# ViT tower on one core: fewer warming products, another first load, residual adds on GpSimd, last products on VectorE, and new instruction lists

## The chip, the cores and the metric

One Trainium2 chip, one of its cores. The metric is the device time in microseconds (us) of one execution of the program. The kernel before is given as the median of three runs. The profile is of one more execution.

## What is computed

Sixteen images of 3 x 96 x 96 are cut into 36 patches each: 576 tokens of width 256. A token embedding is followed by two layers with residuals; every stage takes the layer norm of the running sum `h`.

```python
h = tok(x, W)                                   # [16, 36, 768] @ [768, 256]
h = h + attn0(layernorm(h))                     # 16 heads of 16, latent keys and values, causal
h = h + ffn0(layernorm(h))                      # int8 fake-quantised product, 256 x 256
h = h + attn1(layernorm(h))                     # 16 heads of 64, one shared key/value head, rope, causal
h = h + ffn1(layernorm(h))                      # gate/up/silu/down, 256-1024-256, block fp4 fake quantisation
```

In `ffn1` inputs, weights and the hidden activations are rounded to fp4 in blocks of 16 with a scale per block.

## The kernel before, in words

The 576 tokens are five row tiles (four of 128, the last of 64); attention works in four groups of four images. Each engine runs one flat list of steps, written out by hand: `PE_ORDER`, `ACT_ORDER`, `DVE_ORDER`, `POOL_ORDER` (lines 137 to 173). A step is a name and a tile or group number; what it does stands in the engine's block, and it waits on semaphores for what it needs. An engine never looks past the step it stands at, so the lists set the order of all work.

- The input `emb` has six chunks of 128 partitions by 832 columns (576 of tokens, 256 of weights), 3,328 bytes per partition. Chunk k has its semaphore `d_emb[k]`. SyncE loads partitions 0 to 63 of every chunk (L400), ScalarE partitions 64 to 127 (L488). Behind them SyncE's queue carries, in this order, the small constants (L401), `w_a` (L402), the gate weights (L403), `w_o0_rhs` (L404) and the rest. The step `embed` (L1018, L1024) adds chunk after chunk; `embed.0` does tiles 0 to 2 together.
- ScalarE waits for the constants, casts five of them to bf16 (L493 to L499), then copies the embedded tiles from PSUM to `h` (L524).
- `st0`: statistics of tile i on VectorE (L739 to L742), GpSimd's `rstd` (L428). `nm0`: normalised tile on VectorE (L816). `xn0`: its transpose on TensorE (L946).
- `rhsT`: VectorE's maxima over the int8 weights (L733 to L735). `wmax`, `wmaxT`, `wmaxB`, `wscale`: the scale of one fp4 weight matrix; `wmax` reads 2048 columns on VectorE (L691), `wmaxT` and `wmaxB` each go to TensorE and back to VectorE (L786, L789).
- `shift0`, `prob0`: softmax on VectorE (L768, L770, L775 to L777); `pT0`: transposes of the probabilities (L1109).
- `st2`: VectorE scales the int8 product into `y0` (L840), adds it to `h` (L843), and takes the statistics (L739). GpSimd then makes `rstd` and `neg_mr` (L432 to L437) and ScalarE normalises (`nm2`, L539).
- `q1`: queries of layer 1, eight matmuls of 512 columns in fp32 per tile (L982). GpSimd adds the two halves of the rotation (L470).
- The end, for each tile: `xn3` (L946) transposes the rounded input, `gate` (L982) makes gate and up, `hidden` (L905 and block scales, L704 to L715) makes the hidden tile on VectorE, GpSimd multiplies it by the block's factor (L476), ScalarE's `hhalf` (L656) and VectorE's `fp4` (L724, L725) round it, GpSimd multiplies it by the block's scale (L482), TensorE's `hidT` (L1252) transposes it, `down` (L953) multiplies, and VectorE adds into `h` (L919). SyncE stores it (L414). `ln3` on VectorE rounds the input; its last pass takes tiles 3 and 4 together (L708 to L725, L883, L888).
- PSUM results go through a ring of four banks. A product waits until the bank's last user, four jobs earlier, has been read.
- `WARM` gives, for a step, a number of products of zeros with 72 columns, which `keep_warm` (L971) issues on TensorE just before that step. They first wait for the next ring bank. There are 17 such places with 395 products: 90 at the start, 130 in eleven places between `xn0.1` and `ctx1.3`, and 60, 8, 35, 60 and 20 at the end.

```python
def keep_warm(step, i):
    count = WARM.get((step, i), 0)
    if count and begun[0] >= RING:
        wait_taken(pe, *JOBS[begun[0] - RING][0:2])
    for _ in range(count):
        pe.matmul(ring[begun[0] % RING][:, 0:72], warm_b[:, :], warm_b[:, 0:72], start=True, stop=True)
```

## Time and profile before

| what | value |
|---|---|
| median of 3 runs | 183.41 us (183.16 to 183.51) |
| the profiled execution, its own time | 183.05 us |
| its span, first to last instruction | 181.2 us |
| mean granted TensorE clock | 0.971 |
| TensorE matmul busy | 156.5 us (86%), 2242 instructions |
| VectorE busy | 137.5 us (76%) |
| ScalarE busy | 100.2 us (55%) |
| GpSimd busy | 75.7 us (42%) |

Busy is the time in which at least one instruction of the engine ran. Matmuls overlap in the pipeline, so a mean duration of one is longer than the step from one to the next. An engine's idle time costs something only where another engine then waits for it.

### The profile page before, as it was taken

The page shows a single profiled execution, that of the slowest core. Times are in us where ns is not written, and L with a number is a line of the kernel's source. Part 1 is how long each engine was busy: PE and PEld are TensorE (multiplying, and loading weights), DVE is VectorE, ACT ScalarE, POOL GpSimd, SP SyncE. Part 2 cuts the span into 40 slices and gives each one's busy share as a digit, 9 for nine tenths or more (in the row PEclk, how much of TensorE's full clock was granted, in tenths as well). Part 3 has the DMA queues.
Part 4 walks back from the last instruction along what each step waited for, and adds up shares of the span by engine and source line. Part 5 has one row for each costly group of instructions (what it writes and reads, how often), then busy time and mean ns, then how long its engine had stood idle before and what let it go on. Part 6 is the DMA issues. An engine that isn't in the chain of part 4 may idle for free.

```text
span 181.2 us, 5372 instructions
## 1 busy us (share of the span) xinstructions
PE 156.5 (86%) x2242; PEld 112.8 (62%) x2242; DVE 137.5 (76%) x319; ACT 100.2 (55%) x225; POOL 75.7 (42%) x93
## 2 busy tenths in 40 slices
...
DMA packets 3224, 10.47 MB, mean 58 GB/s; under 512 B 704, under 2 KB 1408, under 8 KB 2560
## 3 DMA queue, kind: packets, MB, share of 16 engines
...
q10 hardware_dynamic: 768, 1.28, 2.7%
...
q14 instruction: 6, 0.05, 0.1%
...
## 4 chain that ended last, share of the span: by engine, by line
PE 57%; DVE 22%; ACT 6%; DMA 5%; issue 5%; SPq 2%; POOL 1%; DVEq 0%; ACTq 0%
PE ring L962 10%; PE ring L982 9%; PE ring L953 7%; DMA cst<-in_constants 5%; PE ring L971 4%; PE ring L1218 3%; PE S L1188 3%; PE ring L1234 3%; PE ring L1172 3%; DVE blk_w L691 2%; PE ring L1223 2%; DVE area_b L905 2%; ACT area_b L506 2%; SPq L400 2%; PE ring L946 2%
## 5 line engine op out<-in xcount | busy, mean ns | idle before, releaser
L971 PE MATMUL ring<-warm_b 128*128 128x72 bf16 x395 | 18.5, 213 | 5.8 <-DVE h L919 1.6
L971 PEld LDWEIGHTS ring<-warm_b 128*128 128x128 bf16 x395 | 16.5, 109 | 8.2 <-DVE h L919 1.9
L739 DVE BATCH_NORM_STATS2 st<-h 128x6 f32<-128x256 f32 x20 | 8.5, 426 | 14.8 <-ACT h L524 14.3
L506 ACT ACTIVATE area_d<-ring 100x288 f32<-100x288 f32 (+2 forms) x32 | 11.7, 409 | 12.8 <-PE ring L1223 10.1
L962 PE MATMUL ring<-w_o_s,area_c 128*128 128x256 f32 (+1 forms) x96 | 16.7, 348 | 0.4 <-issue 0.4
L982 PE MATMUL ring<-w_b_s,xnT 128*128 128x512 f32 (+1 forms) x40 | 16.6, 602 | 0.2 <-ACT xnT L506 0.2
L455 POOL TENSOR_TENSOR wraw<-wraw,blk_w 128x1024 f32<-128x1024 f32 x6 | 11.5, 1933 | 10.2 <-DVE blk_w L803 10.2
L962 PEld LDWEIGHTS ring<-w_o_s,area_c 128*128 128x128 f32 (+1 forms) x96 | 13.6, 173 | 2.8 <-issue 1.3
L465 POOL TENSOR_TENSOR wq<-w_magic,blk_w 128x1024 bf16<-128x1024 bf16 x6 | 11.6, 1927 | 7.9 <-DVE w_magic L725 7.9
L432 POOL TENSOR_SCALAR ve<-mv 128x1 f32<-128x1 f32 x15 | 3.5, 230 | 27.0 <-DVE mv L744 26.5
L482 POOL TENSOR_TENSOR wq<-wq,blk_h 128x1024 bf16<-128x1024 bf16 (+1 forms) x5 | 8.9, 1777 | 13.3 <-DVE wq L725 13.3
L476 POOL TENSOR_TENSOR area_b<-area_b,blk_h 128x1024 f32<-128x1024 f32 (+1 forms) x5 | 8.9, 1773 | 11.3 <-DVE blk_h L712 11.3
L470 POOL TENSOR_TENSOR rope<-rope 128x512 f32<-128x512 f32 x9 | 11.3, 1269 | 2.5 <-DVE rope L762 2.5
L539 ACT ACTIVATE xn<-h,neg_mr,rstd 128x256 f32<-128x256 f32 x15 | 9.0, 598 | 5.8 <-POOL neg_mr L437 5.8
L1018 PE MATMUL S<-area_a 128*128 128x256 f32 x48 | 11.1, 389 | 0.5 <-DMA area_a<-in_emb 0.5
L506 ACT ACTIVATE area_c<-ring 128x288 f32<-128x288 f32 (+1 forms) x22 | 8.1, 436 | 5.4 <-PE ring L953 2.6
L982 PEld LDWEIGHTS ring<-w_b_s,xnT 128*128 128x128 f32 (+1 forms) x40 | 6.3, 179 | 7.2 <-issue 7.2
L428 POOL TENSOR_TENSOR rstd<-ve,mhalf 128x1 f32<-128x1 f32 x5 | 3.0, 592 | 18.6 <-DVE ve L742 18.5
L1018 PEld LDWEIGHTS S<-area_a 128*128 128x128 f32 x48 | 9.2, 196 | 2.1 <-DMA area_a<-in_emb 0.9
L768 DVE TENSOR_REDUCE mx<-S 128x20 f32<-128x720 f32 (+1 forms) x8 | 6.9, 868 | 4.3 <-PE S L1188 3.6
L434 POOL TENSOR_TENSOR rstd<-ve,mhalf 128x1 f32<-128x1 f32 x15 | 8.8, 588 | 1.2
L506 ACT ACTIVATE area_b<-ring,deq 128x512 f32<-128x512 f32 x9 | 6.0, 685 | 5.5 <-PE ring L982 5.3
...
## 6 DMA issues: line engine op xcount, KB each, us to landing
...
```

The lines of the kernel that those rows point to most:

```text
L455: pool.tensor_tensor(y, y, blk_w[:, 4, u * 64:(u + 1) * 64].unsqueeze(2).broadcast_to([P, 64, BLK]), ALU.mult).then_inc(wmuled, 1)
L465: pool.tensor_tensor(v, z, blk_w[:, 1, u * 64:(u + 1) * 64].unsqueeze(2).broadcast_to([P, 64, BLK]), ALU.mult).then_inc(wquant, 1)
L470: pool.tensor_tensor(rope[:, 2 * u, :], rope[:, 2 * u, :], rope[:, 2 * u + 1, :], ALU.add).then_inc(rope_sum, 1)
L476: pool.tensor_tensor(v, v, blk_h[:, i % 2, 4, 0:nb].unsqueeze(2).broadcast_to([P, nb, BLK]), ALU.mult).then_inc(hscaled, 1)
L482: pool.tensor_tensor(v, v, blk_h[:, i % 2, 1, 0:nb].unsqueeze(2).broadcast_to([P, nb, BLK]), ALU.mult).then_inc(hidq, 1)
L506: last = act.activation(o, a, f, scale=s)
L539: act.activation(xn[:, i, :], h[:, i, :], ACT.Identity, bias=neg_mr[:, i:i + 1], scale=rstd[:, i:i + 1]).then_inc(xn_ready[n], 1)
L953: last = pe.matmul(b[0:r, 0:n], lhs(c), rhs_of(c), start=(c == 0), stop=(c == chunks - 1))
L962: last = pe.matmul(b[k * r:(k + 1) * r, 0:n], lhs(c), w[:, c, k * n:(k + 1) * n], start=(c == 0), stop=(c == chunks - 1))
L971: pe.matmul(ring[begun[0] % RING][:, 0:72], warm_b[:, :], warm_b[:, 0:72], start=True, stop=True)
L982: last = pe.matmul(b[p0:p0 + r, :], src[:, c, t * P:t * P + r], w[:, c, half * 512:(half + 1) * 512], start=(c == 0), stop=(c == DC - 1))
L1018: last = pe.matmul(S[:, t, 0:DIM], emb_s[:, k, t * P:(t + 1) * P], emb_s[:, k, N:EMB], start=(k == 0), stop=(k == KC - 1))
```

## The change

- **First load.** Chunk 0 is cut by columns: the first 416 on SyncE's queue, the other 416 on ScalarE's, with all 128 partitions. Chunks 1, 3, 5 are loaded whole by SyncE, chunks 2, 4 whole by ScalarE.
- **Warming products.** Three places are left: 80 at the start, 195 before `xn3.3`, 155 before `hidT.3`; 430 in all. The eleven places in the middle are gone.
- **Residual.** The add of `y0` to `h` moves from VectorE (L843) to a new GpSimd step `add2`; VectorE's statistics become a step of their own, `bn2`, that waits for it. `y0` is written again only when the add two tiles before is done.
- **Last products.** The multiplication of `hidden.4` and those of `fp4.3` and `fp4.4` move from GpSimd to VectorE.
- **Lists.** All four lists are new.

```diff
 WARM = {
-    ("start", 0): 90, ("xn0", 1): 13, ("ckv", 0): 7, ("wmaxB", 1): 12, ("out0", 1): 9, ("out0", 2): 11,
-    ("wmaxT", 2): 9, ("ffn0", 2): 21, ("gate", 0): 9, ("out1", 2): 12, ("pT1", 3): 9, ("ctx1", 3): 10,
-    ("xn3", 3): 60, ("gate", 3): 8, ("down", 1): 35, ("hidT", 3): 60, ("hidT", 4): 20,
+    ("start", 0): 80, ("xn3", 3): 195, ("hidT", 3): 155,
 }
...
         @block.sync
-            for k in range(KC):
-                sp.dma_start(emb_s[0:P // 2, k, :], emb[k, 0:P // 2]).then_inc(d_emb[k], 16)
+            half = (N + DIM) // 2
+            sp.dma_start(emb_s[:, 0, 0:half], emb[0, :, 0:half]).then_inc(d_emb[0], 16)
+            for k in range(1, KC, 2):
+                sp.dma_start(emb_s[:, k, :], emb[k]).then_inc(d_emb[k], 16)
...
         @block.gpsimd
+                elif step == "add2":
+                    r = rows(i)
+                    wait_taken(pool, "ffn0", i)
+                    pool.tensor_tensor(h[0:r, i, :], h[0:r, i, :], y0[0:r, i % 2, :], ALU.add).then_inc(h_ready, 1)
...
         @block.scalar
-            for k in range(KC):
-                act.dma_start(emb_s[P // 2:P, k, :], emb[k, P // 2:P]).then_inc(d_emb[k], 16)
+            half = (N + DIM) // 2
+            act.dma_start(emb_s[:, 0, half:], emb[0, :, half:]).then_inc(d_emb[0], 16)
+            for k in range(2, KC, 2):
+                act.dma_start(emb_s[:, k, :], emb[k]).then_inc(d_emb[k], 16)
...
         @block.vector
                 elif step == "st2":
+                    if i >= 2:
+                        dve.wait_ge(h_ready, i - 1)
                     y = y0[0:r, i % 2, :]
                     dve.scalar_tensor_tensor(out=y, in0=bank("ffn0", i)[0:r, 0:DIM], scalar=am[0:r, 1, i:i + 1],
                                              in1=rsB[0:r, :], op0=ALU.mult, op1=ALU.mult).then_inc(took["ffn0"], 1)
-                    wait_taken(dve, "ffn0", i)
-                    yield (dve.tensor_tensor(h[0:r, i, :], h[0:r, i, :], y, ALU.add))
+                elif step == "bn2":
+                    dve.wait_ge(h_ready, i + 1)
                     yield from statistics(2, i)
...
+                        yield (yield from block_scales(b[:, 0, :], b, UP_S / DOWN_Y / 6.0))
+                        v = hid[:, i % 2, 0:n * 512].rearrange("p (b k) -> p b k", k=BLK)
+                        dve.tensor_tensor(v, v, b[:, 4, :].unsqueeze(2).broadcast_to([P, n * 512 // BLK, BLK]), ALU.mult).then_inc(hscaled_late, 1)
...
+                    if i < 3:
+                        (yield from and_clip(v)).then_inc(hround, 1)
+                    else:
+                        yield (yield from and_clip(v))
+                        v = v.rearrange("p (b k) -> p b k", k=BLK)
+                        dve.tensor_tensor(v, v, blk_h[:, i % 2, 1, 0:nb].unsqueeze(2).broadcast_to([P, nb, BLK]), ALU.mult).then_inc(hidq_late, 1)
...
         @block.tensor
-                            pe.wait_ge(d_emb[k], 32)
+                            pe.wait_ge(d_emb[k], 32 if k == 0 else 16)
```

ScalarE's `hhalf.4` waits for `hscaled_late`, TensorE's `hidT.3` and `hidT.4` for `hidq_late`. Line numbers after the change are higher by 11 to 28 in the engines' blocks.

What the new lists do is shown in three places.

VectorE at the start, from the first normalised tile on. `L816` (`L827` after) is `nm0`, `rs<-w_o_rhs_s` is `rhsT`, `blk_w<-wraw` is `wmax.0`. Before:

```order
L816 TENSOR_SCALAR xn<-h,mv,rstd 128x256
L691 TENSOR_REDUCE blk_w<-wraw 128x128
L693 TENSOR_REDUCE wmax<-blk_w 128x1
L816 TENSOR_SCALAR xn<-h,mv,rstd 128x256 x2
L739 BN_STATS st<-h 128x6
```

After:

```order
L827 TENSOR_SCALAR xn<-h,mv,rstd 128x256
L744 TENSOR_REDUCE rs<-w_o_rhs_s 128x2
L745 TENSOR_SCALAR rs<-rs 128x2
L746 RECIPROCAL rs<-rs 128x2
L827 TENSOR_SCALAR xn<-h,mv,rstd 128x256 x2
L750 BN_STATS st<-h 128x6
```

The reduction of the gate weights left the place between the normalised tiles 0 and 1; it now stands behind the statistics of tile 4. The int8 maxima took its place.

TensorE at the end, from `hidT.0` to the last `hidT`. `warm_b` is a warming product, `down_T,hid_T` is `down`, `wq_0` and `wq_1` are the rounded hidden tiles. Before:

```order
L1252 MATMUL ring<-ident_b,wq_0 128x128 x8
L971 MATMUL ring<-warm_b 128x72 x60
L946 MATMUL ring<-ident_b,xq 128x128 x2
...
L1252 MATMUL ring<-ident_b,wq_1 128x128 x8
L953 MATMUL ring<-down_T,hid_T 128x256 x8
L1252 MATMUL ring<-ident_b,wq_0 128x128 x8
L971 MATMUL ring<-warm_b 128x72 x35
L953 MATMUL ring<-down_T,hid_T 128x256 x16
L971 MATMUL ring<-warm_b 128x72 x60
L1252 MATMUL ring<-ident_b,wq_1 128x128 x8
```

After:

```order
L1280 MATMUL ring<-ident_b,wq_0 128x128 x8
L978 MATMUL ring<-down_T,hid_T 128x256 x8
L996 MATMUL ring<-warm_b 128x72 x195
L971 MATMUL ring<-ident_b,xq 128x128 x2
...
L1280 MATMUL ring<-ident_b,wq_1 128x128 x8
L978 MATMUL ring<-down_T,hid_T 128x256 x8
L1007 MATMUL ring<-gate_T,xqT 64x512 x4
L1007 MATMUL ring<-up_T,xqT 64x512 x4
L1280 MATMUL ring<-ident_b,wq_0 128x128 x8
L996 MATMUL ring<-warm_b 128x72 x155
L1280 MATMUL ring<-ident_b,wq_1 128x128 x8
```

`down.0` moved ahead of `xn3.3` and `down.1` ahead of `gate.4`; `down.2` moved behind `hidT.3`.

VectorE at the very end, from the last block scales on. `area_b<-area_b,blk_h` is the product of `hidden.4`, `wq<-wq,blk_h` that of `fp4`. Before:

```order
L712 RECIPROCAL blk_h<-blk_h 128x32
L724 TENSOR_SCALAR wq_1<-wq_1 128x1024
L725 TENSOR_SCALAR wq_1<-wq_1 128x1024
L919 SCALAR_TENSOR_TENSOR h<-ring,deq,h 128x256
L724 TENSOR_SCALAR wq_0<-wq_0 128x512
L725 TENSOR_SCALAR wq_0<-wq_0 128x512
```

After:

```order
L723 RECIPROCAL blk_h<-blk_h 128x32
L931 TENSOR_TENSOR area_b<-area_b,blk_h 128x512
L735 TENSOR_SCALAR wq_1<-wq_1 128x1024
L736 TENSOR_SCALAR wq_1<-wq_1 128x1024
L941 TENSOR_TENSOR wq_1<-wq_1,blk_h 128x1024
L735 TENSOR_SCALAR wq_0<-wq_0 128x512
L736 TENSOR_SCALAR wq_0<-wq_0 128x512
L941 TENSOR_TENSOR wq_0<-wq_0,blk_h 128x512
```

Three products joined the list, and the add of `down.0` left it.

## Rows read from the trace of the kernel before

**Rows 1.** By stage: length; busy PE, PEld, DVE, ACT, POOL; clock; DMA share, GB/s
```profile
18.00:60.00 42.00, 37.12 (x812) 27.59 (x811) 37.89 (x83) 30.07 (x74) 17.55 (x19) 1.00 0.28 109
65.40:118.50 53.10, 51.96 (x636) 35.16 (x637) 43.97 (x104) 30.31 (x80) 28.71 (x35) 1.00 0.01 2
151.00:158.70 7.70, 0.00 (x1) 0.00 (x0) 6.56 (x17) 3.08 (x4) 1.93 (x1) 0.68 0.00 1
```
**Rows 2.** DMA totals of 8 to 10 us, then of 14 to 16 us
```profile
DMA packets 193, 0.53 MB, mean 266 GB/s; under 512 B 33, under 2 KB 33, under 8 KB 193
...
DMA packets 139, 0.83 MB, mean 413 GB/s; under 512 B 36, under 2 KB 36, under 8 KB 41
```
**Rows 3.** Timeline of the start: start us, us, engine, line, what, count [idle before]
```profile
6.16 0.43 SPq L404 DMA_DIRECT2D w_o_rhs_s<-in_w_o_rhs  x1
6.36 5.70 PE L1018 MATMUL S<-area_a 128*128 128x256 f32 x24
12.57 5.45 PE L1018 MATMUL S<-area_a 128*128 128x256 f32 x24 [0.51 <-DMA area_a<-in_emb]
15.03 0.89 ACT L524 ACTIVATE h<-S 128x256 f32<-128x256 f32 x3
17.97 2.28 DVE L691 TENSOR_REDUCE blk_w<-wraw 128x128 f32<-128x2048 f32 x1
32.71 0.91 DVE L768 TENSOR_REDUCE mx<-S 128x20 f32<-128x720 f32 x1 [0.64 <-PE S L1100]
```
**Rows 4.** DMA issues by line: KB, us from issue to landing
```profile
w_o_rhs_s<-in_w_o_rhs SPq DMA_DIRECT2D x1, 512.0 KB, 13.0
```
**Rows 5.** Timeline of the middle: transposes of probabilities, int8 residual, queries, rotation adds
```profile
45.57 2.38 PE L1109 MATMUL ring<-cst,area_d 128*72 128x128 f32 x20
61.40 0.42 DVE L843 TENSOR_TENSOR h<-h,y 128x256 f32<-128x256 f32 x1
65.47 3.67 PE L982 MATMUL ring<-w_b_s,xnT 128*128 128x512 f32 x8 [0.18 <-ACT xnT L506]
69.63 2.50 POOL L470 TENSOR_TENSOR rope<-rope 128x512 f32<-128x512 f32 x2
```
**Rows 6.** The chain that ended last: first and last of seven warming pieces between, longest gap
```profile
38.09 0.39 PE ring L971 x12
...
44.24 0.98 issue
...
159.34 0.60 PE ring L971 x8
```
**Rows 7.** Timeline of the wait before `xn3.3` and of `gate.3`
```profile
148.88 2.12 PE L971 MATMUL ring<-warm_b 128*128 128x72 bf16 x60
153.26 1.47 DVE L708 TENSOR_SCALAR y<-y,gs6w 128x32 f32<-128x32 f32 x1
158.73 0.61 PE L946 MATMUL ring<-ident_b,xq 128*128 128x128 bf16 x4 [7.73 <-DVE xq L888]
159.04 0.43 DVE L725 TENSOR_SCALAR wq<-wq 128x1024 bf16<-128x1024 bf16 x1
159.84 2.03 DVE L725 TENSOR_SCALAR wq<-wq 128x1024 bf16<-128x1024 bf16 x1
163.39 0.75 DVE L905 SCALAR_TENSOR_TENSOR area_b<-ring,up_scale,area_b 128x512 f32<-128x512 f32 x1 [0.85 <-PE ring L982]
```
**Rows 8.** L982 in the stretches of `gate.2`, `gate.3`: length; busy PE, PEld; clock
```profile
146.40:148.60 2.20, 1.90 (x8) 0.70 (x8) 1.00 0.03 7
159.60:163.28 3.68, 3.54 (x9) 1.11 (x9) 0.50 0.00 0
```
**Rows 9.** Timeline of the last tiles
```profile
157.98 0.69 DVE L888 TENSOR_TENSOR xq<-h_magic,y 128x512 bf16<-128x512 bf16 x1
170.59 1.14 POOL L476 TENSOR_TENSOR area_b<-area_b,blk_h 128x512 f32<-128x512 f32 x1 [1.39 <-DVE blk_h L712]
174.56 1.06 POOL L482 TENSOR_TENSOR wq<-wq,blk_h 128x512 bf16<-128x512 bf16 x1 [0.56 <-DVE wq L725]
```

More of the change, by code:

```diff
@@ L143 @@
-    q1.4 out1.0 pT1.1 wT4.2 scores1.2 ctx1.1 kT1.4 qT1.4 wT4.3 out1.1 xn3.0 gate.0 v1.2 pT1.2 scores1.3 ctx1.2
-    out1.2 xn3.1 v1.3 gate.1 pT1.3 ctx1.3 wT4.4 wT4.5 out1.3 xn3.2 out1.4 gate.2 hidT.0 xn3.3 xn3.4 gate.3
-    gate.4 hidT.1 down.0 hidT.2 down.1 down.2 hidT.3 hidT.4 down.3 down.4
+    embed.0 embed.3 embed.4 xn0.0 xn0.1 xn0.2 ckv.0 q0.0 wmaxT.0 xn0.3 xn0.4 wmaxB.0 k0.0 ckv.1 q0.1 k0.1
+    scores0.0 v0.0 scores0.1 scores0.2 v0.1 wmaxT.1 pT0.0 wmaxB.1 v0.2 v0.3 pT0.1 scores0.3 ctx0.0 rhsQ.0 out0.0
@@ new lines @@
+    ctx0.1 pT0.2 out0.1 pT0.3 ctx0.2 xn1.0 ffn0.0 ctx0.3 out0.2 wT4.0 out0.3 out0.4 xn1.1 xn2.0 wT4.1 ffn0.1
+    q1.0 xn1.2 xn1.3 ffn0.2 xn2.1 wmaxT.2 ffn0.3 k1.0 k1.1 qT1.0 q1.1 v1.0 xn2.2 kT1.0 kT1.1 wmaxB.2 k1.2 qT1.1
+    q1.2 wT4.2 scores1.0 xn2.3 kT1.2 xn1.4 qT1.2 ffn0.4 q1.3 k1.3 scores1.1 pT1.0 v1.1 kT1.3 ctx1.0 qT1.3 out1.0
+    scores1.2 xn2.4 pT1.1 k1.4 v1.2 ctx1.1 q1.4 wT4.3 xn3.0 out1.1 gate.0 pT1.2 kT1.4 qT1.4 ctx1.2 scores1.3
+    out1.2 xn3.1 v1.3 gate.1 pT1.3 ctx1.3 wT4.4 wT4.5 out1.3 xn3.2 out1.4 gate.2 hidT.0 down.0 xn3.3 xn3.4
@@ L146 @@
+    gate.3 hidT.1 down.1 gate.4 hidT.2 hidT.3 down.2 hidT.4 down.3 down.4
 """)
 ACT_ORDER = steps("""
-    embed.0 embed.1 embed.2 xn0.0 embed.3 embed.4 xn0.1 xn0.2 ckv.0 xn0.3 k0.0 xn0.4 q0.0 q0.1 rhsT.0 ckv.1
-    whalf.0 k0.1 whalf.1 exp0.0 exp0.1 v0.0 v0.1 v0.2 pT0.0 pT0.1 ctx0.0 exp0.2 v0.3 exp0.3 rhsQ.0 ctx0.1 nm1.0
-    wT4.0 pT0.2 pT0.3 ln1.0 nm1.1 xn1.0 ctx0.2 wT4.1 ln1.1 ctx0.3 nm2.0 xn1.1 xn2.0 nm1.2 ln1.2 nm1.3 xn1.2
-    nm2.1 whalf.2 nm1.4 xn2.1 qT1.0 nm2.2 ln1.3 xn1.3 kT1.0 ln1.4 xn1.4 xn2.2 kT1.1 qT1.1 whalf.3 nm2.3 nm2.4
@@ L153 @@
-    xn2.3 xn2.4 v1.0 exp1.0 qT1.2 kT1.2 pT1.0 kT1.3 v1.1 ctx1.0 exp1.1 qT1.3 whalf.4 whalf.5 pT1.1 wT4.2 nm3.0
-    ctx1.1 exp1.2 kT1.4 xhalf.0 qT1.4 wT4.3 xn3.0 gate.0 v1.2 pT1.2 nm3.1 ctx1.2 exp1.3 xhalf.1 xn3.1 v1.3
-    gate.1 pT1.3 nm3.2 ctx1.3 hhalf.0 xhalf.2 wT4.4 wT4.5 xn3.2 gate.2 hhalf.1 nm3.3 nm3.4 hidT.0 hhalf.2
-    xhalf.3 xn3.3 xn3.4 gate.3 gate.4 hidT.1 hidT.2 hhalf.3 hhalf.4 hidT.3 hidT.4
+    embed.0 embed.1 embed.2 embed.3 embed.4 xn0.0 xn0.1 xn0.2 rhsT.0 ckv.0 q0.0 xn0.3 xn0.4 k0.0 ckv.1 q0.1 k0.1
```

55 lines of the change are left out of this document (34 added, 21 removed).

## The prediction

> **What bounds the kernel now.** I read the busy time by stage first. From 65.4 to 118.5 us TensorE is busy for 51.96 of 53.10 us: it is the bound there, and only what takes TensorE's time away counts. From 18 to 60 us VectorE is busy for 37.89 of 42.00, more than TensorE's 37.12: most of that stage is VectorE's. From 151.0 to 158.7 TensorE does nothing, its mean granted clock is 0.68, and VectorE works for 6.56 of 7.70 us [rows 1]. So the kernel changes hands: a load at the start, VectorE, TensorE, VectorE, and a chain over four engines at the end. The reader should see in the timeline of the start that `embed` takes 24 matmuls in 5.70 us, waits 0.51 us for a chunk, takes 24 more, and that ScalarE copies the first tile at 15.03 [rows 3]; and in the last rows that the end runs through GpSimd's products [rows 9].
>
> **The first load.** While the twelve half loads run, the DMA engines move 266 GB/s; once one queue of 128-partition loads is left, 413 [rows 2]. The trace shows no 128-partition loads on two queues at once, so both ends are open: the six chunks (6 x 416 KB, 2.5 MB) take 9.4 us at the one rate and 6.1 at the other. I take the second, since half loads are the only slow ones. The Trainium skill, DMA: Bandwidth & Descriptors, Rules for kernel authors, says that transfers to two disjoint partition halves share the same engines anyhow and that one 128-partition transfer should be used; that points the same way. Its rule next to that, that a second issuing queue gives no bandwidth, speaks against more than this.
>
> Then no chunk is waited for. The second 24 matmuls of `embed` take 5.45 us, 0.227 each [rows 3]; with 80 warming products for 90 the first begins some 0.5 us earlier, at 5.8. Tile 0 is ready after 32 of the first 36, and the first copy to `h` can begin near 5.8 + 7.3 = 13.1 instead of 15.03: 1.9 us. `embed.4` now also stands ahead of `xn0.0`, where TensorE had waited.
>
> VectorE's next point is the int8 maxima, put ahead of the second normalised tile. They need `w_o0_rhs`, which landed at 6.16 + 13.0 = 19.2 us [rows 3, 4]. With 3.3 us less of load ahead of it, it lands near 15.9 and the maxima find it there. `wmax.0` (2.28 us, [rows 3]) no longer stands between tiles 0 and 1. VectorE's own sum of work up to `shift0.0` is unchanged, so `shift0.0` (32.71, after 0.64 us of idle, [rows 3]) comes earlier by the 1.9 and most of that idle: 2.4 us. Part of this is lost again: TensorE's list has `pT0.0` between `wmaxT.1` and `wmaxB.1`, twenty transposes of 2.38 us [rows 5] that themselves wait for `prob0.0`, and VectorE stands at `wmaxB.1` with `prob0.1` behind it. I put 0.8 us on that wait, having followed the list step by step, and 0.3 on the residual below. **To the start of the queries (65.47): -1.3 us**, with ends of +2.0 (loads no faster) and -2.4 (the order costs nothing).
>
> **The residual.** VectorE loses five adds of 0.42 us [rows 5], 2.1 us in all. GpSimd's add of 512 columns takes 2.50/2 = 1.25, so 256 columns are an estimated 0.63. Per tile the path from the int8 product to the statistics gets longer by 0.63 - 0.42 and a hand-over, some 0.3 us; VectorE takes `ln1.1` meanwhile, and behind GpSimd's add wait its own `rstd` and, later, the rotation adds, then ScalarE's `nm2`. This stands on the path once, for tile 0, and is in the 1.3. For the others the cover is the 3.67 us of TensorE's queries per tile. What GpSimd does can hold VectorE: L725 took 0.43 us, and 2.03 where GpSimd's product ran [rows 7]. Fast-mode instructions are few beside these adds, so I add nothing. The Trainium skill, GPSIMD Engine Reference, Specifications, also names instructions with two SBUF inputs as contending; if each add held VectorE throughout, that would be 5 x 0.63 = 3.2 us of VectorE's time, 1.1 more than the adds it gave away.
>
> **The middle without warming.** Between 65.4 and 118.5 TensorE's idle time is 53.10 - 51.96 = 1.1 us, and 30 of the warming products lie there. One steps by 2.12/60 = 0.035 us [rows 7], so 1.1 again. Real work is the floor; I take **-1.2** of 2.2. From 118.5 to 151 the chain holds four warming pieces (of seven in all outside the last 10 us, [rows 6]) of 40 products, 1.4 us. They fill waits for copies and sums which stay; I take **-0.8**, between 0 and -1.7.
>
> **The wait before `xn3.3`.** The 60 products end at 151.0 and the transposes come at 158.73, after 7.73 us of idle [rows 7]. The clock fell in that wait: `gate.2` ran at 1.00 (2.4 GHz) with eight matmuls in 1.90 us, `gate.3` at 0.50 (1.2 GHz), with eight in some 3.5 [rows 8]. Now `down.0` (ahead of the wait, about 1.1 us) and 195 x 0.035 = 6.9 us of products run from 150.0 to about 157.9, before the rounded tiles are there; gate at full clock gives back 1.7 us. But `hidden.3` needs VectorE too, which L725's 2.03 us hold until 161.87 [rows 7]. 
>
> **The last products.** GpSimd's `hidden.4` takes 1.14 us, `fp4.4` 1.06 [rows 9], `fp4.3` twice that width. VectorE's like instruction of 512 columns takes 0.69 (L888). So 0.69 for 1.14; 0.69 for 1.06; and about 1.25 for the 1.93 of 1024 columns. The stalls that these put on VectorE's rounding go as well. Against that VectorE now does it all in one row: from the reciprocal of `hidden.4`, product 0.69, rounding 0.8 and product 1.25 of tile 3, rounding 0.6 and product 0.69 of tile 4. That is 4.0 us, where it was 170.59 to 174.56 + 1.06 = 175.62, 5.0 [rows 9]. `down.1`'s add (0.47) now stands ahead of `hidden.4`, and `down.2` hides beside tile 4's transposes. **-1.0** beyond the 0.8, with ends of -2 and 0. The 155 products (5.5 us) wait for the bank of `down.1`, so begin near 166.9 and end near 172.4, just when `hidT.3` is ready; a few tenths late at worst.
>
> **Sum.** -1.3 - 1.2 - 0.8 - 0.8 - 1.0 = -5.1 us on the profiled execution's 183.05: 177.95. The median of the runs is 0.36 above the profiled one, so the median after is **178.3 us**. The measurement of this kernel can tell about 0.2% (0.4 us) from no change.
>
> **Rivals.**
> 1. The chunks load no faster. Two queues are still at work, and the slow rate may belong to two queues, not to half loads. The chunks then land in pairs, the last tile of `embed.0` ends 1 us later than now, the maxima wait for 19.2 us, and everything on VectorE behind is 2.0 later in place of 1.3 earlier: 178.3 + 3.3 = **181.6**. For it: 266 GB/s is all that two queues ever reached. Chance 0.20.
> 2. The new order costs more than I followed: a ring bank or a queue position stalls TensorE between 65 and 140 us and the two middle terms come to nothing. 178.3 + 2.0 = **180.3**. Chance 0.12.
> 3. GpSimd's adds hold VectorE in full, by the specification cited above: 178.3 + 1.1 = 179.4. The trace shows it for fast modes alone. Chance 0.05.
> 4. **Slower.** The clock falls in the middle, where nothing warms any more. It fell after TensorE had idled from 151.0 to some 153.7, and was still at 0.50 in `gate.3`, after 4 us of work: each fall costs 1.7 to 2.5 us of matmuls at half speed, between `ckv` and `ctx1.3`. The longest gap now is 0.98 us [rows 6], and with the products taken out gaps become some 1.5. From three falls on it eats the gain: 178.3 + 3 x 2.3 = **185.2**. It decides where a gap comes near 2.7 us. Against it: TensorE works for 98% of the long stage. Chance 0.05, and 0.03 for one fall or two, near 181.
>
> **Chances.** The forecast's own case has 0.55; its terms' ends give 176.0 to 180.0. The range takes in rivals 1 to 3: **175.9 to 181.9**. Faster by over 0.2%: 0.55 + 0.12 + 0.05 and nearly all of rival 1 and of the one or two falls, less a general doubt about following four lists by hand: 0.90. Within 0.2%: 0.03. Slower: rival 4 and the rest of that doubt, 0.07.
>
> **What would show it.** First load right: `embed`'s matmuls without a DMA wait, DMA above 350 GB/s before 8 us, the first copy to `h` near 13. Rival 1: about 266 GB/s and the copy at 15 or later. Middle: queries of tile 0 near 64, the clock at 1.00 from 10 us on. `gate.3`: granted clock 1.00, eight matmuls in 1.9 us, less than 1.5 us of idle before `xn3.3`. End: reciprocal of `hidden.4` to its last product in 4.0 us. Wrong altogether would be a clock of 0.50 anywhere between 20 and 150 us, or the queries of tile 0 later than 65.5.

## The result, and the profile after

| kernel | executions | median us | range us | mean granted clock |
|---|---|---|---|---|
| before | 4 | 183.46 | 183.16 to 183.51 | |
| after | 4 | 183.94 | 180.52 to 186.79 | 0.981, 0.971, 0.945, 0.945 |
| after, taken again on another chip | 12 | 182.77 (before: 182.99) | 181.03 to 188.13 | 0.981 to 0.915 |

The ratio to before is 0.9864 [0.9823, 0.9906] in the first measurement and 0.9956 [0.9925, 0.9987] in the second; executions over 1.5% above the fastest of the same kernel are left out of both ratios, and here these are five with a mean clock of 0.954 or less, so the ratios flatter this kernel. With all executions counted, the median of 16 is 182.77 us: next to no gain, with a spread of 7.6 us where 29 executions of before spread over 1.4 us (182.3 to 183.72). The forecast was 178.3 us. The profiled execution of after is its fastest: 180.52 us, span 178.6.

The next table cuts the spans at four events of TensorE's timeline: the first query matmul of tile 0, the transposes `xn3.2`, the transposes `xn3.3`, the end. "Middle" is from the first to the second, "wait" to the third, "tail" from there on.

| profiled execution | queries | middle | wait | tail | span | half clock ahead of the queries / in the middle / tail |
|---|---|---|---|---|---|---|
| before | 65.47 | 79.01 | 14.25 | 22.43 | 181.16 | none / none / end of the wait, first 5.2 us of the tail |
| after | 64.58 | 78.06 | 14.29 | 21.71 | 178.64 | 3.4 us / none / 3.4 us |
| after, again | 63.51 | 81.50 | 14.26 | 20.56 | 179.83 | 3.4 us / 6.8 us / none |

**The start.** First the windows of 2 us in the profile of after (length; busy PE, PEld, DVE, ACT, POOL; clock; DMA share, GB/s):
```profile
4.00:6.00 2.00, 2.00 (x35) 1.98 (x33) 0.00 (x0) 0.43 (x1) 0.00 (x0) 1.00 1.03 393
6.00:8.00 2.00, 2.00 (x11) 1.77 (x10) 0.00 (x0) 0.00 (x0) 0.00 (x0) 1.00 1.02 398
8.00:10.00 2.00, 2.00 (x11) 1.74 (x11) 0.00 (x0) 0.00 (x0) 0.00 (x0) 1.00 0.55 143
10.00:12.00 2.00, 2.00 (x11) 1.77 (x10) 0.00 (x0) 0.00 (x0) 0.00 (x0) 1.00 0.68 233
```
The queues from 8 to 10 us (packets, MB, share of the 16 engines), q1 of SyncE and q10 of ScalarE:
```profile
q1 hardware_dynamic: 116, 0.28, 51.1%
q10 hardware_dynamic: 114, 0.01, 3.5%
```
And the timeline of the start (start us, us, engine, line, what, count [idle before]):
```profile
5.58 10.61 PE L1043 MATMUL S<-area_a 128*128 128x256 f32 x48
19.86 0.76 PE L971 MATMUL ring<-cst,xn 128*128 128x128 f32 x4 [1.85 <-DVE xn L827]
...
18.41 0.69 DVE L744 TENSOR_REDUCE rs<-w_o_rhs_s 128x2 f32<-128x512 f32 x1 [2.01 <-DMA w_o_rhs_s<-in_w_o_rhs]
21.52 2.28 DVE L702 TENSOR_REDUCE blk_w<-wraw 128x128 f32<-128x2048 f32 x1
32.13 0.90 DVE L779 TENSOR_REDUCE mx<-S 128x20 f32<-128x720 f32 x1
...
13.38 0.89 ACT L532 ACTIVATE h<-S 128x256 f32<-128x256 f32 x3
```
The load did what was forecast: 393 and 398 GB/s from two queues of whole loads where half loads had 266 [rows 2] (243 to 293 over the windows of 2 us from 4 to 12 us), 48 matmuls without a wait for a chunk, the first copy at 13.38 for 15.03 [rows 3]. But from 8 to 12 us the DMA engines are busy for 0.55 and 0.68 of the time. Queue 10 moves 0.01 MB in 114 packets there: these are the two scalars `s_in_down` and `s_in`, one number broadcast to 128 partitions, 4 bytes a packet. Nearly every second packet is one of them. In before most of the same packets lay at 12 to 14 us, and there the engines stayed busy:
```profile
12.00:14.00 2.00, 1.49 (x8) 1.28 (x8) 0.00 (x0) 0.13 (x1) 0.00 (x0) 1.00 1.11 374
...
q10 hardware_dynamic: 192, 0.01, 7.9%
```
What made them costly in one place and not in the other, no run shows. In after, `w_o0_rhs` is found at 18.41, after 2.01 us in which VectorE waits, and the normalised tile 1 behind it makes TensorE wait for 1.85. `shift0.0` comes at 32.13, 0.58 us earlier than before and not 2.4.

**The middle.** The same stretch of before and of after, then the five stretches of after by their clock:
```profile
65.47:144.48 79.01, 75.34 (x938) 51.32 (x939) 64.42 (x155) 49.22 (x116) 35.37 (x43) 1.00 0.01 2
...
64.58:142.64 78.06, 73.36 (x869) 48.31 (x868) 61.09 (x151) 46.99 (x114) 37.63 (x46) 1.00 0.01 2
...
0.00:53.10 53.10, 45.24 (x739) 35.01 (x740) 34.51 (x83) 28.79 (x70) 17.39 (x24) 1.00 0.48 182
53.10:56.50 3.40, 3.26 (x13) 2.15 (x12) 3.19 (x9) 2.75 (x7) 2.04 (x5) 0.51 0.00 0
56.50:162.40 105.90, 95.32 (x1315) 65.18 (x1314) 85.40 (x202) 63.96 (x144) 53.23 (x67) 1.00 0.01 3
162.40:165.80 3.40, 3.40 (x16) 1.51 (x16) 2.27 (x8) 0.48 (x1) 1.15 (x1) 0.50 0.03 7
165.80:178.60 12.80, 9.52 (x201) 8.47 (x199) 8.03 (x18) 4.42 (x6) 0.79 (x1) 1.00 0.11 36
```
TensorE's work fell by 75.34 - 73.36 = 1.98 us, but its idle time rose from 3.67 to 4.70. Half of what the warming products had taken came back as waits, so 0.95 us are left. And the clock is at 0.5 (1.2 GHz) twice, in the stage from 20 to 60 us and in the tail. The first of these falls, at 53.1, stands behind the longest wait of the whole execution, one of 2.45 us:
```profile
51.89 1.29 PE L1134 MATMUL ring<-cst,area_d 128*72 128x128 f32 x10 [2.45 <-DVE area_d L788]
```
In the second profile of after, the same middle stretch, and the three stretches in which its clock was down:
```profile
63.51:145.01 81.50, 76.67 (x870) 51.38 (x869) 61.39 (x150) 47.27 (x114) 38.61 (x47) 0.96 0.01 2
...
40.00:43.40 3.40, 3.31 (x16) 2.03 (x16) 3.16 (x9) 1.49 (x6) 0.96 (x1) 0.50 0.00 0
70.70:74.10 3.40, 3.40 (x17) 3.40 (x18) 2.17 (x8) 0.66 (x2) 0.98 (x2) 0.50 0.00 0
139.00:142.40 3.40, 3.40 (x20) 3.07 (x21) 1.84 (x8) 2.99 (x6) 0.00 (x0) 0.50 0.00 0
```
and what TensorE did ahead of the second and third:
```profile
68.32 0.63 PE L1156 MATMUL ring<-cst,xi 128*128 128x128 f32 x4 [1.14 <-ACT gate_T L514]
69.54 0.38 PE L978 MATMUL ring<-rhsq,xqT 128*128 128x256 bf16 x2 [0.59 <-issue]
...
134.50 0.40 PE L1243 MATMUL ring<-cst,area_d 128*100 128x128 f32 x2 [0.87 <-ACT area_b L514]
137.66 1.20 PE L1259 MATMUL ring<-area_d,v 36*64 36x288 f32 x16 [0.56 <-issue]
```
TensorE is busy for 76.67 us on the 870 matmuls that took 73.36 (869 records) in the other execution: two falls in this stretch, (76.67 - 73.36) / 2 = 1.7 us each. Ahead of them stands not one long wait but small ones, 1.14 and 0.59, then 0.87 and 0.56 us. The same waits are in the first profile of after (1.01 and 0.58, then 0.88 and 0.56 us), where the clock held. The fall at 40.0 has waits of 1.47 and 0.30 us ahead of it.

**The end.** The timeline of after from `down.0` on:
```profile
149.13 6.50 PE L996 MATMUL ring<-warm_b 128*128 128x72 bf16 x195
156.93 0.45 PE L971 MATMUL ring<-ident_b,xq 128*128 128x128 bf16 x4 [1.30 <-DVE xq L901]
162.35 1.87 PE L978 MATMUL ring<-down_T,hid_T 128*128 128x256 bf16 x8 [1.16 <-issue]
164.14 1.07 PE L1007 MATMUL ring<-gate_T,xqT 128*64 128x512 bf16 x4
...
158.04 2.03 DVE L736 TENSOR_SCALAR wq<-wq 128x1024 bf16<-128x1024 bf16 x1
159.99 1.54 DVE L918 SCALAR_TENSOR_TENSOR area_b<-ring,up_scale,area_b 128x512 f32<-128x512 f32 x2
168.71 0.35 DVE L723 RECIPROCAL blk_h<-blk_h 128x32 f32<-128x32 f32 x1
172.41 0.69 DVE L941 TENSOR_TENSOR wq<-wq,blk_h 128x512 bf16<-128x512 bf16 x1
```
`gate.3` now runs at full clock: its two products on VectorE are in one row at 159.99, held back by the same 2.03 us as in [rows 7]. They end 4.60 us after the transposes `xn3.3` begin (161.53 - 156.93), where it was 5.41 (164.14 - 158.73): 0.81 us, the forecast's 0.8. From the end of the reciprocal (169.06) to the last product (173.10) it is 4.04 us, as forecast. But 1.3 us of idle before `xn3.3`, 0.95 in `gate.3` and 1.16 before `down.1` were left, and the clock fell at 162.4: `down.1` took 1.87 us and `gate.4`'s four matmuls 1.07. That is why the tail is 21.71 us here and 20.56 in the other execution.

### The profile page after: what moved, and what is told of

It is laid out like the page before. It is cut to its first block, busy times and chain, and to the rows that moved or that the text cites. A ratio compares the mean times of both kernels' runs of the same rounds, so it can differ in the third digit from the quotient of the medians.

```text
span 178.6 us, 5437 instructions
## 1 busy us (share of the span) xinstructions
PE 156.7 (88%) x2277; PEld 112.3 (63%) x2277; DVE 133.4 (75%) x317; ACT 100.4 (56%) x225; POOL 74.6 (42%) x95
## 3 DMA queue, kind: packets, MB, share of 16 engines
q10 hardware_dynamic: 720, 1.07, 1.6%
## 4 chain that ended last, share of the span: by engine, by line
PE 45%; DVE 26%; ACT 9%; DMA 8%; issue 6%; POOL 3%; SPq 2%; DVEq 0%; ACTq 0%
PE ring L987 9%; PE ring L1007 8%; DMA w_o_rhs_s<-in_w_o_rhs 8%; PE ring L978 4%; ACT area_b L514 3%; PE S L1213 3%; PE ring L1243 3%; PE ring L1197 2%; PE ring L1259 2%; DVE area_b L918 2%; DVE mx L779 2%; PE ring L1248 2%; PE ring L971 2%; PE ring L1134 2%; DVE area_d L781 2%
## 5 line engine op out<-in xcount | busy, mean ns | idle before, releaser
L996 PE MATMUL ring<-warm_b 128*128 128x72 bf16 x430 | 16.5, 208 | 1.0 <-POOL warm_b L421 1.0
L488 POOL TENSOR_TENSOR wq<-wq,blk_h 128x1024 bf16<-128x1024 bf16 x3 | 5.9, 1964 | 12.9 <-DVE wq L736 12.9
L1043 PE MATMUL S<-area_a 128*128 128x256 f32 x48 | 10.6, 381 | 0.0
L1134 PE MATMUL ring<-cst,area_d 128*72 128x128 f32 x40 | 6.3, 303 | 4.3 <-DVE area_d L788 3.9
L482 POOL TENSOR_TENSOR area_b<-area_b,blk_h 128x1024 f32<-128x1024 f32 x4 | 7.7, 1931 | 4.0 <-DVE blk_h L723 4.0
L918 DVE SCALAR_TENSOR_TENSOR area_b<-ring,up_scale,area_b 128x512 f32<-128x512 f32 x9 | 6.6, 747 | 3.3 <-ACT area_b L514 1.8
```

The source lines that it names most:

```text
L918: dve.scalar_tensor_tensor(out=hid[:, i % 2, u * 512:(u + 1) * 512], in0=bank("up", 2 * i + u)[:, :], scalar=up_scale[:, :], in1=silu[:, i ...
L1043: last = pe.matmul(S[:, t, 0:DIM], emb_s[:, k, t * P:(t + 1) * P], emb_s[:, k, N:EMB], start=(k == 0), stop=(k == KC - 1))
L1134: last = pe.transpose(b[0:W0, at:at + P], prob[:, i % 2, n * W0:(n + 1) * W0], ident)
```

## The experiments

My theory after the result: the load, the wait before `xn3.3` and the last products are as forecast; the missing time is falls of the clock, in places that change from execution to execution, and the late `w_o0_rhs`. Rivals: the new lists themselves are slower; the forecast terms of the end were wrong. All times are medians; ratios are to before on the same chip, with 95% intervals.

**1. After, again.** No edit.

> The changed kernel as it is, in more executions. Theory C (the clock falls in TensorE's unwarmed waits, in some executions more often than in others): the times again spread over 180.5 to 187, with the mean granted clock near 0.98 or 0.97 in the quick ones and 0.945 in the long ones. Rival N (the two long executions were a disturbance of that chip that has nothing to do with the kernel): all executions of one chip agree within 0.5%.

Measured: 182.77 us, ratio 0.9956 [0.9925, 0.9987], clock 0.915 to 0.981. The executions at 0.971 to 0.981 took 181.0 to 182.9 us, those at 0.951 to 0.962 took 182.7 to 185.3, those at 0.944 and 0.915 took 186.2 and 188.1. The spread belongs to the kernel and goes with the clock.

**2. Three waits of after filled.**
```
-    ("start", 0): 80, ("xn3", 3): 195, ("hidT", 3): 155,
+    ("start", 0): 80, ("xn0", 1): 45, ("pT0", 0): 36, ("pT0", 2): 60, ("xn3", 3): 195, ("hidT", 3): 155,
```

> The changed kernel with three fillings of TensorE's longest waits between 17 and 55 us: 45 warming products before xn0.1, 36 before pT0.0, 60 before pT0.2 (about 1.6, 1.3 and 2.1 us). Theory C: no long execution is left, the clock stays at 1.00 before 150 us, all executions within 0.5% near 180. Rival N: the spread stays as in a_again. Rival T (the clock falls in waits after 60 us as well): some long executions remain.

Measured: 183.31 us over six executions of 180.06 to 183.85, where before has 182.99 on this chip: no gain. The profile has falls at 59.0 and 137.6, none ahead of them; the waits just ahead are 0.78 and 0.52, then 0.87 and 0.56 us. With the longest waits filled, falls behind short ones were still there. A rule "only a long wait loses the clock" fell with this run.

**3. Before without its middle products** (the eleven pieces from `xn0.1` to `ctx1.3` left out, nothing else).
```
-    ("start", 0): 90, ("xn0", 1): 13, ("ckv", 0): 7, ... ("out0", 2): 11,
-    ("wmaxT", 2): 9, ... ("ctx1", 3): 10,
+    ("start", 0): 90,
     ("xn3", 3): 60, ("gate", 3): 8, ("down", 1): 35, ...
```
These eleven places hold 122 products. The 130 that the description of the kernel gives them, and the twelve places with 138 products of the expectation, are miscounted; the 8 before `gate.3` stayed in this run.

> The kernel before with its twelve warming places between xn0.1 and gate.3 emptied (138 products), the start and the other end places as they were, lists as before. Theory C: the old lists have no wait above 1.5 us, so the clock holds in most executions and the time is 183.4 less 0.5 to 1.5, that is 182 to 183; if the clock is lost in some executions they are at 186 or above. Rival W (the warming products cost their full 4.8 us): 179.

Measured: 184.41 us (182.63 to 185.87), ratio 1.0051 [1.0020, 1.0082], clock 0.953 to 0.979. In the profiled execution no fall came in the middle, and the middle stretch was only 0.11 us shorter than in before (78.90 for 79.01), though TensorE's busy time in it fell by 2.22 us (75.34 to 73.12): nearly all came back as waits. The longer executions have the lower clocks, 0.953 and 0.963. So on the old lists this part of the change alone makes the kernel slower, by 0.5%.

**4. After with the two scalars loaded late**, by SyncE behind the up weights.
```
-            act.dma_start(gs[:, 3:4], s_in_down.unsqueeze(0).broadcast_to([P, 1])).then_inc(d_sin, 16)
-            act.dma_start(gs[:, 4:5], s_in.unsqueeze(0).broadcast_to([P, 1])).then_inc(d_sin, 16)
...
+            sp.dma_start(gs[:, 3:4], s_in_down.unsqueeze(0).broadcast_to([P, 1])).then_inc(d_sin, 16)
+            sp.dma_start(gs[:, 4:5], s_in.unsqueeze(0).broadcast_to([P, 1])).then_inc(d_sin, 16)
             sp.dma_start(w_b_s[:, :], w_b).then_inc(d_wb, 16)
```

> The changed kernel with the two broadcast loads of one number each (s_in, s_in_down) issued by SyncE behind the up weights, not by ScalarE behind chunk 4. Theory D (their 256 packets of 4 bytes, alternating with the constants and w_a between 8 and 11.5 us, leave the DMA engines idle, share 0.3 to 0.7): the share stays above 0.95 from 3 to 20 us, w_o0_rhs lands near 16.4 in place of 18.4, the second normalised tile starts 1.5 to 2.0 us earlier, and the quick executions are 1.5 to 2 us shorter, 178.5 to 179.3. Rival L (the constants' load itself is slow): the gap stays and w_o0_rhs lands at 18.4.

Measured: 181.95 us (180.58 to 185.14), ratio 0.9935 [0.9902, 0.9969]. The windows of 8 to 12 us in its profile:
```profile
8.00:10.00 2.00, 2.00 (x11) 1.77 (x10) 0.00 (x0) 0.22 (x1) 0.00 (x0) 1.00 1.06 419
10.00:12.00 2.00, 2.00 (x11) 1.74 (x11) 0.00 (x0) 1.04 (x5) 0.00 (x0) 1.00 1.03 425
```
419 and 425 GB/s where after has 143 and 233: here the 4-byte packets were what left the engines idle. VectorE starts on `w_o0_rhs` at 16.33 without a wait, `shift0.0` comes at 30.49. This profile has four falls, and its middle took 84.44 us for 78.06. Of the 1.6 us won at the start (32.13 to 30.49) the medians show 0.8, less than I expected, and the intervals of the two ratios overlap.

**5 and 6. Before with the new first load alone, and with the late scalars too** (the diff's lines of the two load loops and of `pe.wait_ge`; then also the edit of 4).

> The kernel before with the new first load alone (chunk 0 by column halves, the others whole on two queues); old lists, old warming. Theory D: 3,328-byte packets take 131 ns in place of 195, the chunks are there by 8.3 us, the first copy to h starts 1.65 us earlier, at 13.4; but wmax.0 stands between the normalised tiles 0 and 1 and waits for the gate weights, which land no earlier than about 17 to 17.5 us, so most of it is lost at once: 182.3 to 183.0. Rival E (the early start reaches the end of the kernel): 181.3.

> As e4_load, with the two one-number broadcasts behind the up weights on SyncE's queue. Theory D: the gate weights land some 2 us earlier than in e4_load (near 15.5), wmax.0 and all of VectorE behind it begin 1.5 to 2 us earlier than in the kernel before, and the kernel takes 181.2 to 181.8. Rival L: as e4_load.

Measured: 181.85 us, ratio 0.9923 [0.9901, 0.9945], and 180.97 us, 0.9874 [0.9852, 0.9896]. The load alone is worth 1.3 us, the late scalars 0.9; both times are 0.2 to 0.4 us below what I expected. Both keep the clock of before (0.97) and spread over 0.9 and 0.5 us.

**7. Waits filled in twelve more places, late scalars.** After with the edit of 4 and
```
+    ("start", 0): 80, ("xn0", 1): 12, ("pT0", 0): 36, ("pT0", 2): 58, ("xn1", 0): 10, ("ffn0", 0): 8, ("xn1", 2): 24, ("ffn0", 2): 8,
+    ("pT1", 2): 20, ("pT1", 3): 18, ("ctx1", 3): 10, ("down", 0): 25, ("xn3", 3): 195, ("down", 1): 25, ("hidT", 3): 155,
```

> The changed kernel with the late broadcasts of e3_lategs and with warming products in twelve more waits (12 to 58 products each, as long as the waits of the profile after were, less 0.2 us): xn0.1, pT0.0, pT0.2, xn1.0, ffn0.0, xn1.2, ffn0.2, pT1.2, pT1.3, ctx1.3, down.0, down.1. Theory C: the clock stays at 1.00 up to 160 us in every execution, no long execution, all within 0.6% near 178.5 (180.5 less 2 for the load). Rival F (full waits do not protect the clock, its falls come from something else, such as stretches of small matmuls): falls near 40, 70 and 140 us and executions above 182 remain.

Measured: 178.62 us, all five executions at clock 1.00 and within 0.8 us; ratio 0.9751 [0.9727, 0.9774]. Not every wait is gone. In the profile TensorE still waits for 0.90, 1.04, 0.84, 0.78 and 0.95 us, and for 1.30 before `xn3.3`. Three of these stand ahead of the added products themselves, which must wait for their ring bank first (see the rows of the control below).

**8. Before with 260 products in the wait before `xn3.3`** (for 60; the 8 before `gate.3` dropped).

> The kernel before with the long wait before xn3.3 filled by 260 products in place of 60, and none before gate.3; nothing else changed. My prediction's term: gate.3 and gate.4 run at 1.00, and the time falls by 0.8 us, as VectorE's L725 holds the next step: 182.2. Rival G (the whole 1.7 us of matmuls comes back): 181.3. Rival H (nothing, since VectorE's chain is the bound there): 183.0.

Measured: 182.42 us (183.16 for before), ratio 0.9962 [0.9946, 0.9978], clock 0.99 to 1.00. Its tail is 21.49 us for 22.43. Two rows of its timeline: the products reach to within 1.23 us of the transposes.
```profile
149.08 8.62 PE L971 MATMUL ring<-warm_b 128*128 128x72 bf16 x260
158.93 0.45 PE L946 MATMUL ring<-ident_b,xq 128*128 128x128 bf16 x4 [1.23 <-DVE xq L888]
```
The forecast's term for `gate.3`, -0.8 and not -1.7, holds: 0.7 in the medians, 0.94 in the profile.

**9. The change as it is, with the same waits filled** (the table of 7 with 45 before `xn0.1`; scalars early).

> The change as it is, with its broadcasts early on ScalarE's queue, plus warming products in every wait of over 0.4 us (45 before xn0.1, the other fills as in the version of 178.62 us). Separates clock from load. Theory: the clock stays 1.00, the spread falls under 1 us, and what is left against 178.62 us is the late w_o0_rhs, 0.9 us as between the two runs of the new load on the old lists: 179.3 to 179.8 us, which is near the 178.3 us predicted plus the load term. Rival: the waits are not what lost the clock, and the runs spread over 181 to 187 us again.

Measured: 180.33 us, four of six executions at clock 1.00 and within 180.13 to 180.34, two at 0.98 and 182.4 and 182.6. Ratio 0.9884 [0.9835, 0.9934]. Four executions have the clock as expected, two fell all the same. The rest is 1.7 us against 7 (whose chip ran before 0.1 us faster), not 0.9. A likely reason, not shown by a run of its own, is that the new lists put `w_o0_rhs` ahead of tile 1 and so pay more for its lateness than the old ones: VectorE found it at 18.14 for 16.83 in 7.

**10. The old lists with all that helped** (5, 6 and 8 together).

> The kernel before with the new first load, late broadcasts and 260 warming products in the wait before xn3.3: everything that helped except the new lists and the two moves between engines. Theory: the parts add, 180.97 less 0.7 for the end's clock, 180.1 to 180.5 us, so that lists and moves together are worth 1.5 to 1.9 us with the clock held. Rival: lists and moves are worth nothing and the gain was the load and the clock alone, 178.4 to 179.2 us.

Measured: 179.94 us, ratio 0.9819 [0.9792, 0.9845], a few tenths below the sum of the parts. Lists and moves together are worth 1.3 us against 7, with the clock at 1.00 in both.

**11 and 12. Number 7 with one move undone**: in 11 the last products are on GpSimd again, in 12 the residual add is on VectorE.

> The version with all waits filled and late broadcasts (178.62 us), with one part of the change undone: the products of the last tiles' folds and rounded values are back on GpSimd (hidden.3, hidden.4, fp4.3, fp4.4). Theory: the move was worth 1.0 us at the end, as predicted, so 179.4 to 179.8 us. Rival: GpSimd's products were hidden behind the transposes before and VectorE only took the work over, 178.5 to 178.9 us. Clock 1.00 in both, since the end's warming products stay.

> The same version with the layer-1 residual add back on VectorE (five adds of 128x256, no wait on GpSimd). Theory: the add on GpSimd freed VectorE of some 5 x 0.33 us in a stretch where it is the tightest engine, and this is part of the predicted 1.2 us of the middle, so 178.9 to 179.6 us. Rival: the added handshake costs as much as it frees, 178.3 to 178.7 us.

Measured: 178.88 (178.49 to 180.86) and 179.46 us (177.83 to 180.49), on another chip than 7 and with the clock at 0.98 in one execution of six and in three of six. Neither is settled by this: the three executions of 12 at clock 1.00 took 177.8 to 178.6 us. So I ran a control with a margin in the last long wait.

**13 to 16. The control** (7 with 225 for 195 before `xn3.3`), and against it both moves undone, the old first load, and the residual add alone undone.

> The version of 178.62 us with 225 products for 195 before xn3.3, which fills the 1.30 us left there. Control for the next two. Theory: 178.3 to 179.0 us in every execution, clock 1.00, since the products end before the rounded tiles are there. Rival: the last products run past the point where xn3.3 could begin and cost 0.1 to 0.3 us.

> The control with both moves between engines undone: last products on GpSimd, residual add on VectorE. Theory: 0.7 us slower than the control from the last products (the tail of the two profiled executions differed by that, 21.05 against 20.36 us), and nothing from the residual, so 179.0 to 179.6 us. Rival: GpSimd's adds cost in the middle what the last products bring, so that both moves together are worth nothing: within 0.3 us of the control.

> The control with the first load in half loads of 64 partitions again, as before the change. Theory: the load is worth as much on the new lists as on the old ones (183.16 to 181.85, 1.3 us) or somewhat more, since the new lists need w_o0_rhs earlier: 1.3 to 2.5 us slower than the control, so 180.0 to 181.2 us. Rival: w_o0_rhs and not the chunks is what VectorE waits for, and it lands no sooner: within 0.5 us of the control.

> The control of 178.60 us with the residual add alone back on VectorE. Theory: in the control the add on GpSimd brings nothing, since TensorE bounds that stretch; without it the path of tile 0 is 0.3 us shorter, as the prediction had it: 178.1 to 178.6 us, ratio to the kernel before 0.971 to 0.974. Rival: VectorE's five adds do end up on its path, 178.9 to 179.3 us.

| | median us | range us | ratio to before |
|---|---|---|---|
| control | 178.60 | 177.82 to 178.65 | 0.9733 [0.9709, 0.9757] |
| both moves undone | 179.15 | 179.06 to 179.25 | 0.9779 [0.9758, 0.9800] |
| old first load | 181.10 | 180.89 to 182.83 | 0.9898 [0.9866, 0.9929] |
| residual add on VectorE | 178.50 | 178.15 to 178.91 | 0.9749 [0.9729, 0.9769] |

The last tiles in the timeline of both moves undone (VectorE, then GpSimd), and of the control:
```profile
166.68 0.35 DVE L721 RECIPROCAL blk_h<-blk_h 128x32 f32<-128x32 f32 x1
169.00 1.69 DVE L733 TENSOR_SCALAR wq<-wq 128x512 uint16<-128x512 uint16 x1 [0.47 <-ACT wq L665]
...
171.10 1.06 POOL L491 TENSOR_TENSOR wq<-wq,blk_h 128x512 bf16<-128x512 bf16 x1 [0.56 <-DVE wq L734]
```
```profile
166.10 0.35 DVE L724 RECIPROCAL blk_h<-blk_h 128x32 f32<-128x32 f32 x1
169.16 0.28 DVE L736 TENSOR_SCALAR wq<-wq 128x512 uint16<-128x512 uint16 x1
169.80 0.69 DVE L942 TENSOR_TENSOR wq<-wq,blk_h 128x512 bf16<-128x512 bf16 x1
```
From the end of the reciprocal to the last product: 172.16 - 167.03 = 5.13 us with GpSimd, 170.49 - 166.45 = 4.04 without. The rounding of tile 4 took 1.69 us beside GpSimd's product and 0.28 alone. The tails are 21.29 and 20.54 us, 0.75 apart, and the medians 0.55. The residual add is worth nothing that can be measured in either direction. The old first load costs 2.5 us on the new lists (1.3 on the old ones). Two of its six executions, with the clock at 0.988, took 182.6 and 182.8 us for some 181.0 in the others; in the profile of one of them the clock fell at 23.0, behind waits of 1.35 and 0.52 us, in spite of the added products. Its windows from 4 to 8 us, beside two half loads in flight as in before:
```profile
4.00:6.00 2.00, 2.00 (x34) 2.00 (x32) 0.00 (x0) 1.16 (x1) 0.00 (x0) 1.00 1.03 248
6.00:8.00 2.00, 2.00 (x9) 1.52 (x10) 0.00 (x0) 0.12 (x1) 0.00 (x0) 1.00 1.04 268
```
The control's whole program after the start, and `w_o0_rhs` in it:
```profile
6.00:176.00 170.00, 157.79 (x2478) 115.24 (x2476) 133.05 (x316) 99.55 (x224) 73.32 (x87) 1.00 0.14 53
...
16.09 0.69 DVE L745 TENSOR_REDUCE rs<-w_o_rhs_s 128x2 f32<-128x512 f32 x1 [0.80 <-DMA w_o_rhs_s<-in_w_o_rhs]
```
The waits that are left in its middle, with the products behind them:
```profile
66.63 0.95 PE L997 MATMUL ring<-warm_b 128*128 128x72 bf16 x24 [1.04 <-ACT gate_T L515]
117.55 0.82 PE L997 MATMUL ring<-warm_b 128*128 128x72 bf16 x20 [0.84 <-ACT area_b L515]
131.96 0.76 PE L997 MATMUL ring<-warm_b 128*128 128x72 bf16 x18 [0.78 <-ACT area_b L515]
```
The control beats both kernels: 4.6 us under before and 4.2 under after's 182.77, and its five executions lie within 0.83 us. That it comes near the forecast 178.3 is chance: the late scalars and the added products are not in the forecast.

## Why the prediction was wrong

| step | forecast | profile of after | profile, after again | clock held (experiment) |
|---|---|---|---|---|
| to the start of the queries | -1.3 | -0.89 | -1.96 | -1.07 (9) |
| middle, 65 to 151 | -2.0 | -0.95 | +2.49 | +0.26 (9) |
| wait before `xn3.3` | 0 | +0.04 | +0.01 | +0.05 (9) |
| `gate.3` | -0.8 | -0.72 with the next | -1.87 with the next | -0.94 (8) |
| last products | -1.0 | in the row above | in the row above | -0.75 (13, 14) |
| sum | -5.1 | -2.52 | -1.33 | -2.61 (9) |

(Experiment 9 has -1.85 us for the last two rows together, which makes its sum.)

**The step that failed: the middle without warming.** Between 65 and 151 us before has six pieces, 70 products or 2.5 us (39 in the first stretch and 31 in the second; I had 30 and 40). I counted on 2.0 us less time there, and put the loss of the clock down as rival 4 at 0.05 for three falls, "where a gap comes near 2.7 us". Both halves were wrong. The time that I counted did leave TensorE's work (1.98 us), but 1.03 of it came back as waits, which the products had filled. And the clock fell after waits of 0.5 to 1.2 us, one after another. The 2.7 us came from a single wait of 7.73 us, in which TensorE did nothing at all; what several small waits among work do cannot be read from such a row. Before has waits of 0.98, 0.93 and 0.87 us too and kept the clock, with small products between them. I also had the longest gap wrong, "some 1.5": it was 2.45 us, on the new lists, and the clock fell behind it. Rival 4 was the right mechanism with a wrong point of decision: its price of 1.7 to 2.5 us for a fall is 1.7 in the rows above. The prediction's sign of being wrong altogether, a clock of 0.50 between 20 and 150 us, is there in both profiles of after. Experiment 2 shows that filling the longest waits is not enough, 3 that the removal alone makes before slower, 7 and 9 that small products in twelve to fourteen places hold the clock in all of five executions and in four of six; the price is seen in the middle of 9, 79.27 us for 78.06.

By size: with the clock held in most executions, 9 takes 180.33 us, 2.4 less than the 182.77 of after (on a chip where before is 0.3 us slower), so at least this much is the clock. The other 2.0 us above the forecast are nearly all the middle term, which is +0.26 there, added products included, and not -2.0. The Trainium skill, TensorE: Matmul & The Clock Gate, A second HAM failure mode: psum-queue depth-cycling, tells of a kernel in which small idle times between groups of matmuls, frequent enough, make the clock swing. I did not weigh it in the prediction. The runs agree with it: three falls in one execution, and close ahead of two of them no wait over 1.14 us.

**The start: right in its first half, and in its sum by luck.** "I take the second, since half loads are the only slow ones" held (393 GB/s; rival 1 fell), and so did the first copy near 13.1. The place that failed is `w_o0_rhs` "lands near 15.9": it landed at 18.4. I counted bytes ahead of it and left out 256 packets of 4 bytes. In before they left no engine idle; in after the engines were idle for 0.45 and 0.32 of the time while they lasted. With them moved behind the up weights, it was there at 16.09 to 16.33 (4, 13). The Trainium skill, DMA: Bandwidth & Descriptors, Rules for kernel authors, says of many small transfers that one pays mostly overhead. The runs agree in part: in after the engines were idle for 0.45 of the time from 8 to 10 us, while 114 packets of the two scalars' queue passed, and in before the same packets left them busy. In spite of this the queries of after came 0.9 to 2.0 us earlier in its two profiles, around the 1.3 of the forecast. From `shift0.0` to the queries I had 1.1 us lost again (`wmaxB.1` and the residual); measured, 0.3 was won there in the first profile (0.58 to 0.89) and 0.9 in the second (`shift0.0` at 31.68), each with a fall of the clock in it. So a gain up to `shift0.0` that was 1.4 to 1.8 us too large and a loss behind it that did not come made up for each other. The order costs nothing there: from `shift0.0` to the queries it is 32.18 us on the old lists in 10 and 31.81, 32.33 and 32.07 us on the new ones in 7, 9 and the control.

**The wait before `xn3.3` and the last products: the path right, the last products too large.** Experiment 8 gives 0.7 us (0.94 in the tail) for the forecast 0.8, and 13 against 14 gives 0.55 (0.75 in the tail) for 1.0; from reciprocal to last product it is 4.04 us for "4.0" and 5.13 for "5.0". Of the 1.1 us between the two, 0.3 went in the waits behind. In the profile of after the fall at 162.4 took back more than half: 1.15 of 1.87 us. The forecast had the 195 products end at 157.9, 0.8 us ahead of the transposes at 158.73; they ran from 149.13 to 155.63, 0.033 us each for 0.035, and left 1.30 us. Experiment 12, with 195, fell at 157.7 in its profile, while 7, 9 and 11 with the same 195 did not fall in theirs; the control with 225 kept 1.00.

**The residual: nothing, where I had 0.3 us of cost** (13, 16). Rival 3, GpSimd's adds holding VectorE, has nothing for it: the middle took 79.30 us without the adds on GpSimd and 79.28 with them.

**Rival 2, the new order.** With the clock held, lists and moves gain 1.3 us over the old lists (7, 10), of which the moves are some 0.5. So the lists gain near 0.8, and at the start: the middle is 79.30 us with the new lists (14) and 79.02 with the old (10), the tails are 21.29 and 21.49.

**What stays open.** Which of the small waits loses the clock in a given execution, and how much filling is the least that holds it: I tried no subset but 2. Nor is it shown that the filled time is what counts. Three waits of 0.78 to 1.04 us stay in the control, with products behind them and not in them, so the work that the products add may matter as much as the idle time that they take away. No run separates the two. And 9, 12 and the run with the old first load still fell in a third to a half of their executions, 11 in one of six; none in five of the control is too few to call it safe.
